# Layer-norm statistics taken at the end of the stage that finishes the token tiles, in a six-stage kernel

**Trace summary.** How to read it: one execution, slowest core, us unless ns; L and a number is a source line. 1 busy time by engine, 2 the same in 40 slices (tenths; PEclk the granted TensorE clock), 3 DMA queues, 4 the chain that set the end, 5 groups by cost and what they waited for, 6 DMA issues and landing times. The chain is left out here.

```text
span 2204.3 us, 60066 instructions
## 1 busy us (share of the span) xinstructions
PE 2018.7 (92%) x25120; PEld 1572.2 (71%) x25120; DVE 1225.8 (56%) x3363; ACT 1189.6 (54%) x2297; POOL 466.2 (21%) x368
## 2 busy tenths in 40 slices
PE   6999999999999995588997999999999999997874
PEld 4777777777777772357995677777777777775553
DVE  4555555565555557935113356565555556565675
ACT  4555655665566554521322555666565556554671
POOL 3211212222221200211001233333222333300010
PEclk9999999999999997797998999999999999998767
DMA  3111111111111001003663212211121121100000
GB/s 123 42 32 32 32 32 41 38 43 36 32 32 32 7 2 58 0 10 115 210 230 112 57 47 57 56 47 47 48 72 47 51 54 55 35 2 23 1 1 26
DMA packets 68812, 111.08 MB, mean 50 GB/s; under 512 B 14520, under 2 KB 37312, under 8 KB 68544
## 3 DMA queue, kind: packets, MB, share of 16 engines
q1 hardware_dynamic: 68544, 107.23, 16.4%
HBM read 106.17 MB, written 1.05 MB: 49 GB/s over the span
## 5 line engine op out<-in xcount | busy, mean ns | idle before, releaser
L748 DVE CUSTOM_DVE_ANT_0 maps_d<-scores_d,mask_scaled_d 128x512 f32<-128x512 f32 (+1 forms) x512 | 263.6, 571 | 229.4 <-PE scores_d L531 229.4
L748 DVE CUSTOM_DVE_ANT_0 maps_a<-scores_a,no_mask_a 128x512 f32<-128x512 f32 (+1 forms) x512 | 263.6, 571 | 227.3 <-PE scores_a L531 227.3
L541 PE MATMUL turn_a<-const,maps_a 128*128 128x128 f32 (+1 forms) x1664 | 247.8, 279 | 0.2 <-ACT mapsT_a L666 0.2
L541 PE MATMUL turn_d<-const,maps_d 128*128 128x128 f32 (+1 forms) x1664 | 247.7, 279 | 0.2 <-ACT mapsT_d L666 0.2
L666 ACT ACTIVATE mapsT_d<-turn_d 128x512 f32<-128x512 f32 (+1 forms) x288 | 167.0, 593 | 147.1 <-PE turn_d L541 147.0
L666 ACT ACTIVATE mapsT_a<-turn_a 128x512 f32<-128x512 f32 (+1 forms) x288 | 167.0, 593 | 147.0 <-PE turn_a L541 146.9
L671 ACT ACTIVATE maps_a<-maps_a,neg_max_a 128x1024 f32<-128x1024 f32 (+1 forms) x256 | 222.5, 952 | 1.0 <-DVE neg_max_a L755 1.0
L671 ACT ACTIVATE maps_d<-maps_d,neg_max_d 128x1024 f32<-128x1024 f32 (+1 forms) x256 | 222.5, 952 | 1.0 <-DVE neg_max_d L755 1.0
L541 PEld LDWEIGHTS turn_d<-const,maps_d 128*128 128x128 f32 (+1 forms) x1664 | 184.7, 141 | 28.7 <-issue 0.8
L541 PEld LDWEIGHTS turn_a<-const,maps_a 128*128 128x128 f32 (+1 forms) x1664 | 184.6, 141 | 28.8 <-issue 0.8
L262 POOL CAST ctx_hi_a<-raw_a 128x1024 fp32r<-128x1024 f32 (+1 forms) x60 | 51.7, 862 | 524.2 <-issue 501.0
(11 more groups left out here) (408 smaller groups left out, 4382.7 us busy)
## 6 DMA issues: line engine op xcount, KB each, us to landing
w_c<-in_L_ffn_W SPq DMA_DIRECT2D x30, 1024.0 KB, 6.8
raw_a<-in_ctxT SPq DMA_DIRECT2D x48, 512.0 KB, 3.7
raw_d<-in_ctxT SPq DMA_DIRECT2D x48, 512.0 KB, 3.7
mask_scaled_d<-in_mask SPq DMA_DIRECT2D x32, 400.2 KB, 5.4
raw_a<-in_ctxT SPq DMA_DIRECT2D x16, 65.0 KB, 2.1
raw_d<-in_ctxT SPq DMA_DIRECT2D x16, 65.0 KB, 6.9
x<-in_x SPq DMA_DIRECT2D x1, 1024.0 KB, 5.6
Wk_c_b<-in_L_attn_Wk_c SPq DMA_DIRECT2D x1, 1024.0 KB
```

The costliest lines, as they stand in the source:

```text
L541: ins = nc.tensor.transpose(TP[at % 2][0:r, P * j:P * j + P], maps[g % 2][:, j, P * t:P * t + r], chip.ident)
L748: nc.vector.tensor_tensor_reduce(maps[b][:, j, cols], SC[j][:, 0:w], mf[m % 2][:, cols] if masked else none[:, 0:w], 1.0, NEG, ALU.add, AL ...
```

**Timings so far.**

| what | value |
|---|---|
| time, median of three runs | 2207.51 us |
| profiled execution: its time, its span | 2206.13 us, 2204.3 us |
| PE busy | 2018.7 us (92%) |
| DVE busy | 1225.8 us (56%) |
| ACT busy | 1189.6 us (54%) |
| statistics at the start of B, C, E, F | 8 of 0.43 us and 8 of 0.18 us in each |
| table load of ACT at the start of B, C, E | 1.28 us, beside the statistics |

**Computes.**

```
x = x + L0_xattn(layernorm(x), ctx)        # stage A, cross attention over 1601 keys
x = x + L0_rwkv(layernorm(x))              # stage B, two layer norms of its own inside
x = x + L0_experts(layernorm(x))           # stage C, 8 experts, the best one per token
x = x + L1_xattn(layernorm(x), ctx, mask)  # stage D, cross attention with a mask
x = x + L1_differential(layernorm(x))      # stage E, differential attention
x = x + L1_depths(layernorm(x))            # stage F, 48 of 64 tokens pass a projection
# layernorm(v) = (v - mean) / sqrt(var + 1e-5), over 256 columns; x is 16 x 64 x 256, f32
```

**Change tried.**

`measure` takes one tile's statistics (`bn_stats`, then `bn_aggr`) into two tiles that live through all stages. Stages A, B, D and E call it on each finished tile, and `norm_stage` of B, C, E and F skips its own statistics. A and D, and B, also run a root of one column on ACT near their end, so that ACT's table for the root is loaded there.

```diff
+def measure(nc, chip, link, n):
+    link(nc.vector.bn_stats(chip.stats[:, n, :], chip.x[:, n, :]))
+    link(nc.vector.bn_aggr(chip.mv[:, n, :], chip.stats[:, n, :]))
...
@@ norm_stage
-            for n in range(NT):
-                link(nc.vector.bn_stats(stats[:, n, :], x[:, n, :]))
-            for n in range(NT):
-                link(nc.vector.bn_aggr(mv[:, n, :], stats[:, n, :]))
+            if not measured:
+                for n in range(NT):
+                    link(nc.vector.bn_stats(stats[:, n, :], x[:, n, :]))
+                for n in range(NT):
+                    link(nc.vector.bn_aggr(mv[:, n, :], stats[:, n, :]))
...
@@ cross_by_rows (stages A and D), ScalarE, then VectorE
+                    if t == BY_DVE.stop and g + 1 == GROUPS:
+                        nc.scalar.activation(std[:, 0:1], std[:, 0:1], ACT.Sqrt)
...
                 nc.vector.tensor_tensor(chip.x[:, n, :], chip.x[:, n, :], PJ[:, 0:D], ALU.add).then_inc(out_added, 1)
+                if n:
+                    dve.wait_ge(out_added, n)
+                    measure(nc, chip, link, n - 1)
...
             add_output(NT - 1)
+            dve.wait_ge(out_added, NT)
+            measure(nc, chip, link, NT - 1)
@@ output_stage (stage E)
                                         ps[q][:, :].rearrange("p (a c) -> p a c", c=D), ALU.add).then_inc(added, 1)
+                dve.wait_ge(added, q + 1)
+                for n in range(2 * q, 2 * q + 2):
+                    measure(nc, chip, link, n)
@@ mix_halves (stage B), VectorE, then ScalarE
                     nc.vector.tensor_tensor(chip.x[:, n, :], chip.x[:, n, :], gate[q][:, n % TH, :], ALU.add).then_inc(summed_up, 1)
+                    if n > TH:
+                        dve.wait_ge(summed_up, n)
+                        measure(nc, chip, link, n - 1)
...
             finish(0)
+            for n in range(TH):
+                dve.wait_ge(summed_up, n + 1)
+                measure(nc, chip, link, n)
             finish(1)
+            dve.wait_ge(summed_up, NT)
+            measure(nc, chip, link, NT - 1)
...
             gate_out(1)
+            nc.scalar.activation(std[:, 0:1], std[:, 0:1], ACT.Sqrt)
```

More of the change, by code:

```diff
@@ L122, in _, with norm_stage @@
             sp.wait_ge(loaded, 32)
-def norm_stage(nc, chip, x, y, yT, weights, affine=None, twice=False, more_sync=None, more_pool=None, tag=""):
+def norm_stage(nc, chip, x, y, yT, weights, affine=None, twice=False, more_sync=None, more_pool=None, measured=False, tag=""):
     with ExitStack() as ctx:
@@ L136, in sem @@
             return chip.sem(name + tag)
-        stats, mv = sb("stats", [P, NT, 6]), sb("mv", [P, NT, 2])
+        stats, mv = (chip.stats, chip.mv) if measured else (sb("stats", [P, NT, 6]), sb("mv", [P, NT, 2]))
         var, std, rstd, again = [sb(n, [P, NT]) for n in ("var", "std", "rstd", "again")]
@@ L791, in finish @@
                                                ALU.mult, ALU.add).then_inc(out_step, 1)
+            link = counted(dve, norm_chain)
             def add_output(n):
@@ L797, in add_output @@
                 nc.vector.tensor_tensor(chip.x[:, n, :], chip.x[:, n, :], PJ[:, 0:D], ALU.add).then_inc(out_added, 1)
-            link = counted(dve, norm_chain)
+                if n:
+                    dve.wait_ge(out_added, n)
+                    measure(nc, chip, link, n - 1)
             def sums(q):
@@ L866, in output_stage @@
         ps = [ctx.enter_context(nc.psum_tensor(f"o{i}{tag}", [P, BANK], F32)) for i in range(4)]
-        done = chip.sem("o_done" + tag)
+        done, added, measured = [chip.sem(n + tag) for n in ("o_done", "o_added", "o_measured")]
         block = ctx.enter_context(nc.Block())
@@ L880, in _ @@
         def _(dve):
+            link = counted(dve, measured)
             for q in range(NT // 2):
@@ L884, in _ @@
                                         chip.x[:, 2 * q:2 * q + 2, :],
-                                        ps[q][:, :].rearrange("p (a c) -> p a c", c=D), ALU.add)
+                                        ps[q][:, :].rearrange("p (a c) -> p a c", c=D), ALU.add).then_inc(added, 1)
+                dve.wait_ge(added, q + 1)
+                for n in range(2 * q, 2 * q + 2):
+                    measure(nc, chip, link, n)
 def rwkv_stage(nc, chip, dram, tag):
@@ L911, in target @@
             return shifted[:, h, NB // 2 * q:NB // 2 * q + NB // 2, 1:T + 1]
-        norm_stage(nc, chip, chip.x, y, target, weights, affine=(cols["ln1_g"], cols["ln1_b"]), twice=True, tag=tag)
+        norm_stage(nc, chip, chip.x, y, target, weights, affine=(cols["ln1_g"], cols["ln1_b"]), twice=True,
+                   measured=True, tag=tag)
         mix_halves(nc, chip, y, shifted, mixes, cols["time_first"], (cols["ln2_g"], cols["ln2_b"]), wt, wkc, wvc, tag)
@@ L1343, in experts_stage @@
                    [(wr[:, :, :], dram["L0_ffn_Wr"]), (tables[:, :], dram["dispatch_tables"]),
-                    (b2[:, :], dram["L0_ffn_b2"]), (b1[:, :, :], b1_d)], tag=tag)
+                    (b2[:, :], dram["L0_ffn_b2"]), (b1[:, :, :], b1_d)], measured=True, tag=tag)
         dispatched_experts(nc, chip, y, yT, wr, tables, b1, b2, w1_d, w2_d, tag)
@@ L1666, in differential_stage @@
                         enumerate(("q1", "k1", "q2", "k2"))]
-            norm_stage(nc, chip, chip.x, y, lambda h, q: yT[:, h, BANK * q:BANK * q + BANK], weights, tag=tag)
+            norm_stage(nc, chip, chip.x, y, lambda h, q: yT[:, h, BANK * q:BANK * q + BANK], weights, measured=True,
+                       tag=tag)
         q, kT, v = sb("q", [P, NB, 2, T]), sb("kT", [P, TOK]), sb("v", [P, NB, P])
@@ L1970, in depths_stage @@
                    [(w[:, :, :], chan(dram["L1_ffn_w_block"])),
-                    (wr[:, :], dram["L1_ffn_w_router"].rearrange("(o d) -> o d", o=1).to_broadcast([P, D]))], tag=tag)
+                    (wr[:, :], dram["L1_ffn_w_router"].rearrange("(o d) -> o d", o=1).to_broadcast([P, D]))],
+                   measured=True, tag=tag)
         prod, out = sb("prod", [P, NT, D]), sb("gelu", [P, NT, D])
@@ L2077, in build @@
         chip.ident = chip.cst("ident")
+        chip.stats = ctx.enter_context(nc.sbuf_tensor("x_stats", [P, NT, 6], F32))
+        chip.mv = ctx.enter_context(nc.sbuf_tensor("x_mean_var", [P, NT, 2], F32))
         load_constants(nc, chip, dram)
```

**Forecast.** The prediction took the joints between stages as the bound: chains of DVE, ACT and PE waiting for statistics, no engine busy for long. Its joints summed to +2.1 - 3.4 - 3.4 - 2.1 = -6.8 us, from 2207.5 to 2200.7 us, range 2196.0 to 2206.5.

**After the run.** New time over old: 0.9975, so close to no change.

The kernel with the change takes 2200.02 us (median of 20 runs, 2198.39 to 2204.01), the kernel before 2206.08 us (median of 20 runs, 2203.5 to 2208.95). The ratio is 0.9975, with a 95% interval of 0.9969 to 0.9981: some 5.5 us less by the ratio and 6.1 us by the medians, a gain that is clear of the noise and about a quarter of a percent. The profiled execution spans 2197.2 us, 7.1 us less than the one before.

A forecast was written before the change was run, and what follows sets the result against it.

The forecast's parts named there:

- the 0.3% that was rated as likely as not: Whole kernel: faster by over 0.3% was given chance 0.52, within 0.3% 0.44, slower by over 0.3% 0.04.
- B to C: End of B, start of C: most measurements fit DVE's waits, three stay in the tail (2.0 us); gain 3.4 us.
- E to F: End of E, start of F: a pair's measurements (1.34 us) overrun DVE's wait, ending it 2.0 us later; gain 3.4 us.
- A to B: End of A, start of B: 1.34 us tail plus 0.8 us delays, nothing back because copies wait for Wv_c; cost 2.1 us.
- D to E: End of D, start of E: 2.1 us tail and delays, perhaps 1.2 us to E's loads, of 5.4 us; gain 2.1 us.
- The measurements between DVE's moves: Last groups of A: a few measurements exceed the slack of some 0.48 us and cost 0.8 us more.
- tail and delays in D: End of D: measurements behind the last addition and between DVE's moves cost 2.1 us, as in A.
- The sum: All four joints: +2.1 - 3.4 - 3.4 - 2.1 = -6.8 us.
- The slower outcome that was named: Twelve measurements in A and D delay PE by 0.67 us each, loads bind C and F at 1.5 us each: 2210 us.
- The table: ACT's preloaded table for the root: its load falls into idle time of ACT; no cost was added.

**Why the prediction was right.**

The prediction was 2200.7 us, and the time is 2200.02 us, with the gain a little below the 0.3% that was rated as likely as not.

**The main cause.** A joint is here the end of one stage and the start of the next. The change takes the measurements of eight tiles, 5.36 us, out of the start of four stages, 21.4 us in all, puts them into the stages before at about 0.67 us a tile, and gains 5.5 to 6 us. Two joints make the gain: B to C took 14.09 us and takes 10.81 us, E to F took 18.53 us and takes 15.47 us. A kernel in which only these two joints are changed took 2198.37 us, ratio 0.9966 (0.9956 to 0.9976), no slower than the whole change (ratio 0.9975). The joints behind the two cross-attention stages, A to B and D to E, give next to nothing. At A to B the reason is that the block that got shorter ends on the load of B's weights. With the big loads of B no longer waited for there, and the small loads of E made earlier, the change was worth some 10 to 12 us instead of 5.5 to 6 (2201.12 us without it, 2191.04 us with it), and of the 4.5 us that the four joints gained by this, 4.3 us came at A to B. At D to E the loads are one cause beside two others, told below; that split is read from the traces, and no run separates them.

**B to C: gain of 3.4 us predicted, 3.28 us measured.** The reasoning held in every part: five tiles are measured while DVE waits for PE, and three stay in the tail.

**E to F: gain of 3.4 us predicted, 3.06 us measured.** The prediction said that the two measurements of a pair of tiles, 1.34 us, overrun DVE's wait of 1.04 us for PE, so that DVE ends 2.0 us later. They do: DVE's additions now follow each other at 2.08 us, where PE delivers a pair every 1.73 us. The 2.0 us were added up short: 1.34 us behind the last addition and 0.30 us at each of the three pairs before it make 2.2 us, and a gain of 3.1 us. The last variance step came 9.46 us after the first addition instead of 12.50 us.

**A to B: cost of 2.1 us predicted, 0.76 us measured.** The prediction put 1.34 us behind the last addition and 0.8 us between DVE's moves, and gave B nothing back, because its copies wait for a load that is issued as late as A ends. That B gives nothing back was right: its copies start when the load of Wv_c lands, and with that load out of the way the same joint gained 3.55 us. The size was off in two terms. The measurements between DVE's moves cost 0.40 us, not 0.8 us (29.26 to 29.66 us from first to last addition), since two copies that used to wait 0.48 us for PE now run right behind the copy before them. And the last load, issued 1.87 us later counted from the first addition, let the copies start only 0.76 us later. This joint repeats to some 0.3 us: without measurements in A it took 51.85 and 52.15 us in two traces, with them 52.61 us, and 52.94 us where the early root was left out.

**D to E: gain of 2.1 us predicted, 1.10 us measured.** This is the step that fell short. Of the 5.4 us taken from E's start, 2.1 us were expected back as tail and delays in D, and 1.2 us were to go to E's loads, which become the limit. The loads did become the limit, but they took 2.2 us: from the variance step to the next block it went from 5.96 to 8.15 us. And a term was missing, the clock. PE waited 3.54 us instead of 1.31 us before E's first projections. The stretches of the kernel before (us of the stretch; busy us and count of PE, PEld, DVE, ACT and POOL; granted clock; DMA) around that wait and the first projections:

```profile
2023.30:2024.50 1.20, 0.00 (x0) 0.01 (x1) 0.00 (x0) 0.94 (x3) 0.00 (x0) 1.00 0.00 0
2024.53:2028.00 3.47, 3.47 (x8) 1.59 (x9) 3.40 (x5) 1.44 (x2) 3.47 (x4) 1.00 0.01 2
```

The same of the changed kernel, the wait in two parts:

```profile
2015.80:2017.50 1.70, 0.00 (x1) 0.00 (x0) 0.00 (x0) 1.01 (x2) 0.00 (x0) 1.00 0.21 36
2017.50:2019.35 1.85, 0.01 (x1) 0.04 (x1) 0.00 (x1) 0.04 (x1) 0.03 (x1) 0.87 0.07 4
2019.35:2022.85 3.50, 3.50 (x5) 1.65 (x6) 3.43 (x5) 1.44 (x2) 3.50 (x4) 0.58 0.00 0
2022.85:2027.00 4.15, 4.15 (x11) 1.82 (x10) 2.90 (x5) 0.24 (x1) 0.47 (x1) 1.00 0.01 4
```

Before, the clock was still granted in full (2.4 GHz) when the projections came; after, it had fallen in the longer wait, and the first 3.5 us ran at 0.58 of full speed on average, mostly at 1.2 GHz: 5 matmuls against 8. The first kT came 0.87 us later for it, counted from the block's start (6.71 against 5.84 us): the DVE step ahead of it now waits 0.92 us for PE and waited for nothing before. Even the 1.10 us hold a stroke of luck: in this execution D's last output projection met the full clock (granted 1.00) and took 1.10 us, where the trace of the kernel before has 2.04 us (granted 0.50), and so have the changed kernel without the early root and the one with the loads out of the way. Without that, the joint brings 0.2 us (1.10 - 0.94), and the kernel without the early root, whose D measures its tiles too, has 47.65 us there against 47.92 us. The parts add up: from the last addition to the variance step 3.63 us are gained (6.87 to 3.24 us), the measurements between DVE's moves cost 0.41 us, the loads 2.19 us, the clock 0.87 us, and the luck is 0.94 us.

**The sum.** -6.8 us were predicted and -6.68 us stand in the four joints of the two traces. That agreement is luck: 1.3 us too much cost behind A cancelled 1.0 us too much gain behind D and 0.5 us too much gain at the other two joints. So is some of the agreement of the times: the forecast started from 2207.51 us, the median of three runs, where 20 runs have 2206.08 us, and 1.4 us too much there met a gain of 6.8 us, 0.7 us more than the 6.1 us of the medians.

**The slower outcome that was named.** As the way to a slower kernel, 2210 us, the prediction named that each of twelve measurements in the last groups of A and D delays PE by its full 0.67 us, and that loads bind C and F too. It did not come: the delays were 0.40 us in A and, at an equal clock of the last projection, 0.41 us in D, and from the variance step to the next block C took 6.00 us before and after, F 6.03 and 6.01 us.

**The table.** ACT's table load was said to fall into idle time, and it did. Without the early root, C's first block took 7.06 instead of 6.00 us from the variance on; at B and E, whose first blocks end on loads, no such loss shows. The Trainium skill, page "ScalarE: Activation LUTs", section "What ACT_TABLE_LOAD costs", gives 1283 ns for the load and about 2.66 us for a switch with the drain. The trace agrees with the first figure (1.28 us); here, on an ACT that had been idle for 18 us, the switch cost 1.06 us on the path and no more, and where the two differ the measurement decides.

**What to carry to other kernels.**

Work taken out of the head of a stage is worth only the distance to the next thing that ends there: look first at which load, and not only which engine, the block behind it waits for, and move the load together with the work. Work put into a tail costs in full what stands behind the last input, and spread over the inputs before it is free only where the engine outpaces its supplier. A joint shortened in part may also leave TensorE idle for longer at a worse place, and the granted clock of the first matmuls behind it belongs in the sum (0.87 us here).

**What the runs showed that was not expected.**

- The loads of B landed faster when the statistics had been taken before. From the issue of Wv_c to ACT's copies it was 10.46 and 10.74 us in the two traces with the statistics at the start of B (the kernel before, and the one with only two joints changed), and 9.35 and 9.67 us in the two without. What does this was not tried; DVE's work beside the loads is a guess.
- The same projection of D took 1.10 us in the profiled execution of the changed kernel and 2.04 or 2.05 us in the five other traces, at a granted clock of 1.00 and 0.50. What decides between the two was not found: two of the five have the same measurements in D. And the 20 runs of the kernel before cover 5.45 us, as much as the change is worth. Differences of a microsecond at a joint had to be read from the traces, where a stretch that ends on no load repeats within some hundredths (C's first block: 6.00 us in the traces of the kernel before and of the change).
